# The second normalisation and the choice of experts, moved into the last attention head, on one Trainium2 core

## The chip, the cores and the metric

One core of one Trainium2 chip runs the kernel. The metric is the device time of one execution in microseconds (us); the figure for a kernel is the median of its runs.

## The reference

x is 1354 rows of 256, adj 1354 by 1354 and mostly zero. With eight heads of width 256 and eight experts, of which each row uses its best two:

```python
def attention(x, adj):                 # x normalised row by row
    q, k, v = ((x @ W).reshape(8, n, 256) for W in (Wq, Wk, Wv))
    a = softmax(where(adj == 0, -1e6, q @ k.T / 16 + adj + adj))
    a = where(adj == 0, 0, a)
    return concat_heads(a @ v) @ Wout
x = x + attention(layernorm(x), adj)
y = layernorm(x)
top, idx = top_k(y @ Wg + bg, 2)
gates = softmax(top)
h = gelu(y @ W1[e] + b1[e]);  o = h @ W2[e] + b2[e]     # for every expert e
x = x + y + sum over k of gates[k] * o[idx[k]]
```

## The kernel before, in words

Everything of float32 is computed as two float16 halves (upper and lower), with three products for each one. Each engine has a program of its own, and they meet in semaphores; the order on each engine is written out by hand.

**Attention.** The rows stand in eleven tiles of 128 (T = 11, the last with 74 rows). For each head the projections are made in fifteen groups (`project`, `project_out`), and then, for tile t, `scores(h, t)` on TensorE, `row_logits` (L770), `row_shift` (L776) and `probs_lo` (L783) on VectorE, `probs` (L592, exp) and `probs_hi` on ScalarE. The probabilities are turned by two DMA transposes that SP issues in `turn` (L365 for the upper half, L369 for the lower). `attend(h, t)` (L1182 for the upper half, L1186 for the lower) multiplies them with v, three tiles behind the scores (LAG = 3); v already holds Wout. `gather_rows` (L788 to L795) adds the result to `acc`. `stats2` (L696) takes the statistics of a finished tile in the last head.

**Between attention and experts.** Ten tiles' variances are taken together after tile 9 (`row_vars`, L702, L704), their root on ScalarE (L638), and the reciprocal in `row_scales`. `expert_inputs(t)` normalises a tile into `yn` (L713) on VectorE; ScalarE makes the upper half of `ynsp` (L656) and VectorE the lower (L814). TensorE turns each tile (L1237), ScalarE copies it to `ynT` (L659), and six small products give the gate logits of the tile in `glog_ps`. When all eleven are there (`gate_done`), VectorE adds bg (L921), takes the best eight of each row (L925) and their indices (L929), and makes one-hot rows of the two chosen (L931 to L939). TensorE counts the rows ahead of each (`rank`, L1250 to L1255). From counts to a place in a list of 29 blocks of 128 rows, one expert a block, goes VectorE's chain L942 to L968, and from there one-hot matrices `block_hot` (L971) and `row_hot` (L975); GpSimd makes `block_id` (L537). Their product (L1261) gives `token`, the row number of every place (L978, L981).

**Experts.** GpSimd gathers rows of `yn_rows` by token (L542), four blocks ahead. The first two blocks are turned on TensorE (L1270), the others by DMA (`x_turn`, L437). `w1_low` (L1022) copies part of a block's weights by a register that is read from `block_expert`. A block is `block_H`, gelu, `h_parts`, `block_O`, `y_rows`, and GpSimd adds it to `out` by an indirect DMA (L565), which needs the base rows (normalised y plus x, L667) stored before. All products made by the helper `three` have line L1096.

**Queues and memory.** Heads share one arena with the experts' data (`m` and `f` are two maps of it). Expert 0 is loaded (L400) ahead of turn 0 of the last head, 1 and 2 behind turn 10, 3 and 4 behind the last addition to `acc`, 5 to 7 between the first blocks. SP also stores `yn_rows` (L423, L424), loads b2 (L426) and stores the base rows (L432). GpSimd splits expert weights and stores them (L499) until the last head begins.

## Time and profile before

| | |
|---|---|
| median of 3 runs | 1083.86 us (1082.01 to 1084.38) |
| the profiled execution's own time | 1084.11 us |
| its span, first to last instruction | 1082.2 us |
| TensorE busy | 1030.6 us, 95% |
| VectorE busy | 682.3 us, 63% |
| ScalarE busy | 447.0 us, 41% |
| GpSimd busy | 324.3 us, 30% |

The sum of a prediction is made against the profiled execution, whose span and own time differ by 1.9 us. An engine's busy share is over the whole span; what one stretch is worth is read from the rows of that stretch.

### The profile page before, as it was taken

What the parts mean: (1) busy time and instruction counts of PE and PEld (TensorE: products, weight loads), DVE (VectorE), ACT (ScalarE), POOL (GpSimd) and SP (SyncE); (2) the same over time, 40 slices, a digit from 0 to 9 for tenths busy, and PEclk for the clock granted to TensorE, in tenths of its full rate; (3) what the DMA queues carried; (4) which work ended last, traced back from release to release, by engine and by line L of the source; (5) the groups of instructions that cost most, each with busy time, mean ns of one, the idle gap of its engine ahead of it and who ended that gap; (6) DMA issues with size and microseconds to landing.
All of it is one profiled execution on the core that took longest, in us unless ns stands there. A gap on an engine that the chain in (4) does not pass through costs nothing.

```text
span 1082.2 us, 24152 instructions
## 1 busy us (share of the span) xinstructions
PE 1030.6 (95%) x9638; PEld 823.3 (76%) x9638; DVE 682.3 (63%) x1231; ACT 447.0 (41%) x689; POOL 324.3 (30%) x226
## 2 busy tenths in 40 slices
PE   5998999999999999999999999999999975999996
PEld 5765896788668866886788679766977754999995
DVE  6898547754675477557655764576457676666664
ACT  5553334433453344334333533443344462344442
POOL 0000055206420632163225322532230002455543
PEclk9998999999999999999999999999999985999998
DMA  9664726682777278628662766377545699745452
GB/s 351 229 108 85 139 98 132 130 166 79 134 147 149 79 146 138 145 79 160 134 135 94 159 132 124 103 149 137 117 140 109 108 290 356 197 76 76 75 75 31
DMA packets 302156, 149.13 MB, mean 138 GB/s; under 512 B 271232, under 2 KB 290934, under 8 KB 300896
## 3 DMA queue, kind: packets, MB, share of 16 engines
q1 hardware_dynamic: 291872, 123.20, 51.6%
q0 software_dynamic: 10176, 24.39, 9.2%
q8 instruction: 80, 1.31, 0.5%
q14 instruction: 28, 0.23, 0.1%
HBM read 56.96 MB, written 23.61 MB: 74 GB/s over the span
## 4 chain that ended last, share of the span: by engine, by line
PE 86%; DVE 7%; DMA 4%; issue 2%; ACT 1%; POOLq 0%; POOL 0%; SPq 0%; DVEq 0%; ACTq 0%
PE ps L1096 58%; PE ps L1182 18%; PE ps L1186 9%; DMA arena<-arena 2%; DVE arena L760 1%; DVE arena L770 1%; ACT arena L574 1%; DVE arena L783 1%; DVE arena L806 1%; DMA arena<-yn_rows_dram,arena 1%; DVE arena L821 1%; DVE arena L804 0%; PE ps L1104 0%; DMA arena<-in_x_dram 0%; DMA out_dram<-arena 0%
## 5 line engine op out<-in xcount | busy, mean ns | idle before, releaser
L1096 PE MATMUL ps<-arena 128*128 128x169 f16 (+7 forms) x6570 | 710.3, 269 | 11.1 <-issue 3.1
L1096 PEld LDWEIGHTS ps<-arena 128*128 128x128 f16 (+1 forms) x6570 | 529.5, 99 | 176.4 <-issue 8.7
L1182 PE MATMUL ps<-arena 128*128 128x256 f16 (+1 forms) x1936 | 225.9, 273 | 0.4 <-DMA arena<-arena 0.4
L592 ACT ACTIVATE arena<-arena,shift 128x1354 f32<-128x1354 f32 x88 | 125.4, 1425 | 234.2 <-DVE arena L783 204.5
L1182 PEld LDWEIGHTS ps<-arena 128*128 128x128 f16 (+1 forms) x1936 | 189.0, 98 | 26.0 <-issue 0.7
L770 DVE CUSTOM_DVE_ANT_0 arena<-ps,arena 128x1354 f32<-128x1354 f32 x88 | 137.7, 1565 | 92.5 <-PE ps L1096 58.5
L783 DVE TENSOR_TENSOR arena<-arena 128x1354 f16<-128x1354 f32 x88 | 153.1, 1740 | 54.8 <-DMA arena<-arena 28.6
L492 POOL TENSOR_TENSOR arena<-arena,wscale 128x1024 f32<-128x1024 f32 x32 | 63.4, 1980 | 412.2 <-DMA arena<-in_L_ffn_W_dram 330.0
L574 ACT ACTIVATE arena<-ps 128x676 f16<-128x676 f32 (+5 forms) x139 | 102.7, 744 | 199.1 <-PE ps L1096 198.0
L821 DVE SCALAR_TENSOR_TENSOR arena<-ps,arena 128x678 f16<-128x678 f32 (+3 forms) x120 | 108.6, 915 | 108.1 <-ACT arena L574 108.0
L574 ACT ACTIVATE arena<-arena 128x1354 f16<-128x1354 f32 (+4 forms) x120 | 138.8, 1163 | 74.9 <-DMA arena<-arena 68.1
L1186 PE MATMUL ps<-arena 128*128 128x256 f16 (+1 forms) x968 | 120.2, 272 | 0.0
L675 ACT ACTIVATE arena<-ps,b1T 128x128 f32<-128x128 f32 x232 | 64.3, 377 | 106.7 <-DVE arena L1033 87.2
L1186 PEld LDWEIGHTS ps<-arena 128*128 128x128 f16 (+1 forms) x968 | 94.1, 97 | 11.8
L565 POOL DMA_INDIRECT out_dram<-arena x29 | 50.6, 1745 | 83.3 <-DVE arena L1043 42.9
L496 POOL TENSOR_TENSOR arena<-arena 128x1024 f16<-128x1024 f32 x32 | 74.2, 2319 | 2.5
L494 POOL TENSOR_TENSOR arena<-arena,zero 128x1024 f16<-128x1024 f32 x32 | 67.9, 2123 | 2.5
L795 DVE SCALAR_TENSOR_TENSOR acc<-ps,norm,acc 128x256 f32<-128x256 f32 x88 | 42.6, 484 | 31.0 <-PE ps L1186 27.6
L1040 DVE SCALAR_TENSOR_TENSOR arena<-ps,arena 128x256 f32<-128x256 f32 x29 | 12.3, 424 | 48.7 <-PE ps L1096 40.5
L1033 DVE SCALAR_TENSOR_TENSOR arena<-arena 128x512 f16<-128x512 f32 x58 | 40.2, 692 | 2.0
L542 POOL DMA_INDIRECT arena<-yn_rows_dram,arena x29 | 30.4, 1047 | 13.9 <-issue 7.9
L537 POOL TENSOR_TENSOR arena<-arena 128x319 f16<-128x319 f16 x2 | 1.6, 812 | 91.6 <-DVE arena L971 91.6
(134 smaller groups left out, 318.6 us busy)
## 6 DMA issues: line engine op xcount, KB each, us to landing
arena<-in_L_ffn_W_dram SPq DMA_DIRECT2D x32, 512.0 KB, 4.5
w_split_dram<-arena POOLq DMA_DIRECT2D x32, 512.0 KB, 5.1
arena<-w_split_dram SPq DMA_DIRECT2D x8, 2048.0 KB, 11.4
arena<-in_adj_dram SPq DMA_DIRECT2D x1, 4062.0 KB, 17.2
arena<-arena SPq DMA_TRANSPOSE x203, 3.7
arena<-in_L_gnn_Wk_dram SPq DMA_DIRECT2D x4, 512.0 KB, 6.4
arena<-in_L_gnn_Wq_dram SPq DMA_DIRECT2D x4, 512.0 KB, 8.9
arena<-in_L_gnn_Wv_dram SPq DMA_DIRECT2D x4, 512.0 KB, 12.0
```

The costliest lines, as they stand in the source:

```text
L492: gp.tensor_tensor(src, src, wscale[:].to_broadcast([P, 1024]), ALU.mult).then_inc(s["piece_scaled"], 1)
L494: gp.tensor_tensor(split_out[:, 0, :], src, zero[:].to_broadcast([P, 1024]), ALU.add).then_inc(s["piece_hi"], 1)
L496: gp.tensor_tensor(split_out[:, 1, :], src, split_out[:, 0, :], ALU.subtract).then_inc(s["stage_free"], 1)
L574: return A.activation(dst, src, ACT.Copy, scale=scale)
L592: A.activation(prob[:, 0:N], logits, ACT.Exp, bias=shift[:], scale=1.0 / HALF, accum_out=col(sums, t)).then_inc(s["exp_done"], 1)
L675: last = A.activation(hid[:, ft * P:(ft + 1) * P], flat[:, 512 * H_BANK + ft * P:512 * H_BANK + (ft + 1) * P], ACT.Gelu, bias=b1T[:, bass. ...
L770: V.tensor_tensor_reduce(logits, flat[:, 512 * S_BANK[t % 2]:512 * S_BANK[t % 2] + N], bias[:, t, :], HALF / S_LOGIT, -3.0e38, ALU.add, AL ...
L783: V.tensor_tensor(prow[:, 1, 0:N], prob[:, 0:N], prow[:, 0, 0:N], ALU.subtract).then_inc(s["p_lo"], 1)
L821: V.scalar_tensor_tensor(lo, src, scale, hi, ALU.mult, ALU.subtract).then_inc(s["proj_lo"], 1)
L1096: last = M.matmul(dst, lhs(a), rhs(b), start=start and n == 0, stop=stop and n == 2)
L1182: last = M.matmul(out_ps, probT[0:k, i % 2, 0, c * P:(c + 1) * P], vo[0:k, b, c, :], start=c == 0 and b == 0, stop=False)
L1186: last = M.matmul(out_ps, probT[0:k, i % 2, 1, c * P:(c + 1) * P], vo[0:k, 0, c, :], start=False, stop=c == T - 1)
```

## The change

The arena's maps are put in another order, so that `ynsp`, `ynT`, `yn`, `xb`, `yb`, `row_hot`, `w1_lo` and `b2bc` lie where the projections' weights were, which are free early in the last head. Expert 0 now lies over the first rows of `bias` and needs logits 0; experts 1 to 4 need all logits, 5 the last exp, 6 and 7 the last attention product. Normalisation, splits, gate products and choice are done in batches of tiles: 0 to 2 and 3 to 5 within the last head, with the root by a power on GpSimd and a Newton step, and turned by DMA; 6 and 7, 8 and 9, and 10 behind the last scores, with ScalarE's root and turned on TensorE. `yn` and the upper half are both made on ScalarE. The choice of tiles 0 to 9 and its ranks don't wait for tile 10. Integer steps of the block numbers are replaced by a float rounding with FLOOR, `block_id` is made on VectorE, and each tile's rows are stored by GpSimd. Many semaphores are merged into counters of steps. The last head's results go to other PSUM banks (`LAST_O_BANK`), so attend(7) waits for tile 6's addition and attend(8) for the logits of tile 9.

Its core as a diff (lines that only merge or rename semaphores, and the two maps, are left out):

```diff
+BATCHES = ((0, 3), (3, EARLY), (EARLY, 8), (8, T - 1), (T - 1, T))
...
@@ sync, last head @@
             sp.wait_ge(s["proj_done"], GROUPS * h + 12)
-            expert_in(0)
             for t in range(T):
                 turn(h, t)
+                if t == 0:
+                    sp.wait_ge(s["logits_done"], T * h + 1)
+                    expert_in(0)
                 if t == 2:
...
+                    sp.dma_start(b2bc, b2.partition_broadcast(P)).then_inc(s["b2_loaded"], 16)
+                if t == 7:
+                    for k in range(3):
+                        row_turn(k)
+                if t == 9:
+                    for k in range(3, EARLY):
+                        row_turn(k)
-            expert_in(1)
-            expert_in(2)
-            yn_tiles = ynsp.rearrange("p t s d -> p t (s d)")
-            for a, b in ((0, 5), (5, T)):
-                sp.wait_ge(s["ynsp_lo"], b)
-                sp.dma_start(yn_rows[a * P:b * P, :]...).then_inc(s["yn_stored"], 16)
-            sp.dma_start(yn_rows[NP:N + P, :], ...).then_inc(s["yn_stored"], 16)
-            sp.wait_ge(s["acc_done"], T * H + 1)
-            sp.dma_start(b2bc, b2.partition_broadcast(P)).then_inc(s["b2_loaded"], 16)
+            sp.wait_ge(s["logits_done"], T * H)
+            for e in range(1, 5):
+                expert_in(e)
+            sp.wait_ge(s["exp_done"], T * H)
+            expert_in(5)
             experts_in(range(3))
-            for e in range(3, 5):
-                expert_in(e)
             sp.wait_ge(s["base_ready"], T)
             for rows, view in token_rows(out, acc[:, :, :]):
                 sp.dma_start(rows, view).then_inc(s["base_stored"], 16)
+            sp.wait_ge(s["av_done"], T * H)
...
@@ gpsimd @@
-            for k in range(2):
-                pool.wait_ge(s["block_hot_ready"], k + 1)
-                gp.tensor_tensor(block_id[:, k, :, :], ...)
+            for n, (a, b) in enumerate(((0, 3), (3, EARLY))):
+                pool.wait_ge(s["var2_done"], n + 1)
+                gp.tensor_tensor(rstd[:, a:b], std[:, a:b], minus_half[:, 0:b - a], ALU.pow).then_inc(s["guess2_done"], 1)
+            for t in range(T):
+                pool.wait_ge(s["ynsp_lo"], t + 1)
+                rows = ynsp[:, t, :, :].rearrange("p s d -> p (s d)")
+                gp.dma_start(yn_rows[t * P:(t + 1) * P, :], rows).then_inc(s["yn_out"], 16)
+                if t == 0:
+                    gp.dma_start(yn_rows[NP:N + P, :], rows[0:N + P - NP, :]).then_inc(s["yn_out"], 16)
             pool.wait_ge(s["token_ready"], 1)
-            pool.wait_ge(s["yn_stored"], 48)
-            pool.wait_ge(s["gate_done"], 1)
+            pool.wait_ge(s["yn_out"], 16 * (T + 1))
...
@@ scalar, behind probs_hi of the last head @@
+                    if last and t == 6:
+                        for k in range(3):
+                            row_scaled(k)
+                            row_hi(k)
+                    if last and t == 8:
+                        for k in range(3):
+                            row_base(k)
+                    if last and t == 9:
+                        for k in range(3, EARLY):
+                            row_scaled(k)
+                            row_hi(k)
...
+            A.activation(act_dummy[:, 1:2], zero[:], ACT.Sqrt)
+            root(3, 6, 8);  row_scaled and row_hi of 6, 7;  row_base of 3 to 5
+            root(4, 8, 10);  row_scaled and row_hi of 8, 9;  row_base(6)
+            row_T_out(6);  row_T_out(7);  root(5, 10, 11);  row_T_out(8);  row_hi(10)
+            row_T_out(9);  row_T_out(10);  row_base of 7 to 10
...
@@ vector, last head, t = 6 and 9 (n = 1, 2), then 7 and 10 @@
+                    if last and t in (6, 9):
+                        row_vars("2", t - 6, t - 3, EPS * S_ACC * S_ACC)
+                    if last and t in (7, 10):
+                        row_lo(3 * (t // 3) - 6)
+                        row_lo(3 * (t // 3) - 5)
...
+                    if last and t in (6, 9):
+                        ln_newton(n, 3 * n - 3, 3 * n)
+                        ln_bias(n, 3 * n - 3, 3 * n)
+                        ln_base(n, 3 * n - 3, 3 * n)
...
@@ vector, behind the last logits @@
                 if last:
+                    row_vars("2", 6, 8, EPS * S_ACC * S_ACC)
                     gather_rows(h, T - 3)
                     stats2(T - 3)
                     probs_lo(h, T - 1)
+                    ln_root(3, 6, 8);  ln_bias(3, 6, 8)
+                    top_two(0)
+                    row_lo(6);  row_lo(7)
                     gather_rows(h, T - 2)
                     stats2(T - 2)
-                    row_vars("2", 0, T - 1, ...);  row_scales("2", 0, T - 1, 1)
-                    for t in range(5):
-                        expert_inputs(t)
+                    row_vars("2", 8, 10, EPS * S_ACC * S_ACC)
+                    ln_base(3, 6, 8)
+                    ln_root(4, 8, 10);  ln_bias(4, 8, 10)
+                    top_two(1)
+                    row_lo(8);  row_lo(9)
+                    ln_base(4, 8, 10)
                     gather_rows(h, T - 1)
...
+                    stats2(T - 1)
+                    row_vars("2", T - 1, T, EPS * S_ACC * S_ACC)
+                    ln_root(5, T - 1, T);  ln_bias(5, T - 1, T)
+                    row_scaled(T - 1);  row_lo(T - 1)
+                    top_two(2)
+                    choose(1, 0, T - 1)
+                    ln_base(5, T - 1, T)
+                    top_two(3)
+                    choose(2, T - 1, T)
...
+            place(1, 0, T - 1, rank)
+            place(2, T - 1, T, rank_last[:, 0:1, :])
+            V.tensor_scalar(padc, rank_last[:, 1, :], P // 2 - 0.5, FLOOR, ALU.add, ALU.add)
+            V.tensor_scalar(padf, padc, FLOOR, None, ALU.subtract)
+            V.tensor_tensor_scan(ends, onesr, padf, 0.0, ALU.mult, ALU.add)
+            V.tensor_tensor(base, ends, padf, ALU.subtract)
+            V.tensor_tensor(pick, one, base..., ALU.mult)
+            V.tensor_reduce(basep, pick, AX.X, ALU.add)
+            V.tensor_tensor(blockf, basep, block_e, ALU.add)
             for k in range(2):
                 V.tensor_tensor(block_hot[:, k, :, :], ..., ALU.is_equal)
+                V.tensor_tensor(block_id[:, k, :, :], block_hot[:, k, :, :], ids..., ALU.mult)
             for k in range(2):
-                for t in range(T):
-                    V.tensor_scalar(row_hot[:, k, t, :], iota_f, rowf[:, k, t:t + 1], None, ALU.is_equal)
+                rows_hot(2, k, 0, T)
...
@@ tensor, behind the last head's loop @@
-            for t in range(T - LAG, T):
-                attend(H - 1, t)
...
+            attend(H - 1, T - 3)
+            for t in range(3):
+                gates(t)
+            attend(H - 1, T - 2)
+            for t in range(3, EARLY):
+                gates(t)
+            attend(H - 1, T - 1)
+            row_T(6);  row_T(7);  row_T(8);  row_T(9)
+            for t in range(EARLY, T - 1):
+                gates(t)
+            row_T(10);  gates(10)
...
```

New functions, each in one line. `row_turn(t)`: DMA transpose of ynsp's tile t into ynT, behind ynsp_lo. `top_two(g)`: adds bg, V.max and V.max_index for the tiles of group g (0 to 2, 3 to 5, 6 to 9, 10). `choose(n, a, b)`: idxf, two one-hots, chosen. `place(n, a, b, ranks)`: pick, reduce, floor, block_e, neg_row. `ln_root`: reciprocal of ScalarE's root. `ln_bias`, `ln_base`: small per-row scales and biases. `row_T`, `row_T_out`: a tile turned on TensorE and copied by ScalarE. `row_scaled`, `row_hi`, `row_lo`, `row_base`: yn, the upper and the lower half of ynsp, and the base rows from acc. `rows_hot`: row_hot with iota_n and neg_row. EARLY is 6. `rank` counts for tiles 0 to 9 behind chosen_ready 1, `rank_last` for tile 10 and the totals behind chosen_ready 2.

## Rows read from the trace of the kernel before

**Rows 1.** The page: shares of the last chain; one group of attention products.
```profile
PE 86%; DVE 7%; DMA 4%; issue 2%; ACT 1%; POOLq 0%; POOL 0%; SPq 0%; DVEq 0%; ACTq 0%
...
L1182 PE MATMUL ps<-arena 128*128 128x256 f16 (+1 forms) x1936 | 225.9, 273 | 0.4 <-DMA arena<-arena 0.4
```

**Rows 2.** The chain of waits between attention and experts: start us, us, what.
```profile
880.22 0.49 DVE acc L795
...
888.30 0.34 PE ps L1096 x6
...
890.01 1.54 DVE arena L929 x12
...
892.33 0.26 DVE arena L939
...
893.55 0.18 DVE arena L942
...
896.47 0.89 DVE arena L971 x2
897.36 1.32 DVE arena L975 x2
...
900.44 1.75 PE ps L1261 x11
...
902.45 0.20 DVE arena L981
...
902.92 5.54 DMA arena<-yn_rows_dram,arena
...
909.79 5.30 PE ps L1096 x48
```

**Rows 3.** A window: PE, PEld, DVE, ACT, POOL busy, PEclk, DMA share, GB/s.
```profile
912.00:915.00 3.00, 3.00 (x31) 3.00 (x30) 0.00 (x0) 1.14 (x4) 0.00 (x0) 0.50 0.76 313
```

**Rows 4.** Timeline of VectorE, and the row of ScalarE's L667.
```profile
863.13 1.57 DVE L770 CUSTOM_DVE_ANT_0 arena<-ps,arena 128x1354 f32<-128x1354 f32 x1 [2.42 <-PE ps L1096]
...
871.28 1.55 DVE L783 TENSOR_TENSOR arena<-arena 128x1354 f16<-128x1354 f32 x1
...
888.95 0.85 DVE L925 MAX8 arena<-arena 128x8 f32<-128x8 f32 x11
...
907.18 0.69 DVE L1022 COPY arena<-arena 128x2048 f16 x1 [1.24 <-SPq L406]
...
L667 ACT ACTIVATE acc<-acc,base_bias,base_scale x11: 584/585/586, 891.7 to 896.6; 128x256 f32<-128x256 f32 x11
```

**Rows 5.** Timeline of TensorE: upper-half products of turns 1 and 10.
```profile
820.69 2.57 PE L1182 MATMUL ps<-arena 128*128 128x256 f16 x22
...
874.34 2.56 PE L1182 MATMUL ps<-arena 128*128 128x256 f16 x22 [0.42 <-DMA arena<-arena]
```

**Rows 6.** Timeline of SP's queue: issues of turns 0, 1, 9 and 10.
```profile
807.43 1.50 SPq L369 DMA_TRANSPOSE arena<-arena  x1
812.01 1.37 SPq L365 DMA_TRANSPOSE arena<-arena  x1
...
866.93 1.76 SPq L369 DMA_TRANSPOSE arena<-arena  x1
870.68 1.38 SPq L365 DMA_TRANSPOSE arena<-arena  x1
```

**Rows 7.** Landing of experts 0, 1 and 2, x_turn(4), all transposes; issues of L499.
```profile
DMA to landing us min/median/max: 8.8/8.8/8.8
...
DMA to landing us min/median/max: 8.5/10.9/13.4
...
DMA to landing us min/median/max: 8.1/8.1/8.1
...
arena<-arena SPq DMA_TRANSPOSE x203, 3.7
...
L499 POOL DMA_DIRECT2D w_split_dram<-arena x32: 748/751/981, 142.7 to 793.0; - x32
```

More of the change, by code:

```diff
@@ L258, in build @@
         w_loaded = [sem(f"w_loaded{c}") for c in range(12)]
+        y_turned = [sem(f"y_turned{r}") for r in range(2)]
         x_in = [sem(f"x_in{r}") for r in range(XR)]
@@ new lines, in _ @@
+            V.tensor_tensor_scan(ends, onesr, padf, 0.0, ALU.mult, ALU.add).then_inc(s["ends_step"], 1)
+            dve.wait_ge(s["ends_step"], 3)
+            V.tensor_tensor(base, ends, padf, ALU.subtract).then_inc(s["ends_step"], 1)
+            dve.wait_ge(s["ends_step"], 4)
+            dve.wait_ge(s["place_step"], 4)
+            V.tensor_tensor(pick, one, base.unsqueeze(1).unsqueeze(1).to_broadcast([P, 2, T, E]), ALU.mult).then_inc(s["base_step"], 1)
+            dve.wait_ge(s["base_step"], 1)
```

452 lines of the change are left out of this document (273 added, 179 removed).

## The prediction

> **What bounds the kernel now.** I read the page first: TensorE carries 86% of the chain that ended last, and its largest attention group has 0.4 us of idle time before it in the whole run [rows 1]. So time can only come from stretches in which TensorE stands. The page's slices show one, between the last attention product and the first expert block. I then followed the chain through it [rows 2]. The last tile's result is added to acc at 880.22, the last gate product ends at 888.64, the choice is made at 892.6, the block numbers at 896.5, token is written at 902.65, the gather lands at 908.46, and block 0's products start at 909.79. The reader should see that nearly every row is a short VectorE instruction that waits for the one before. That stretch is the whole field of this change; the 172 us of expert blocks behind it, and the heads ahead of the last, keep their instructions. The twelve steps from L942 to the one ahead of L971 take 2.92 us [rows 2], 0.24 each; I count 0.21 for those of 8 to 22 columns and 0.35 for those of 160 to 176.
>
> **The sum** is made against the profiled execution, whose own time of 1084.11 us is its span and 1.9 us around it; it stands 0.25 us above the median of 1083.86. A measurement here can tell 0.2% (2.2 us) from nothing.
>
> **A. Start of the last head.** Expert 0's load moves from before the first turn to behind it. In the trace that turn's second transpose is issued at 807.43 and the issue lasts 1.5 us; the load would follow at 808.95. The next turn is issued at 812.01 [rows 6] on the same queue. What a transpose costs behind a load is bounded by two rows. A turn lands in 3.7 us where nothing is ahead of it; the one row transpose that the trace has behind an expert's load took 8.1 [rows 7], 3.8 after that load would have landed. Expert 0 itself took 8.8 [rows 7], so here it lands near 817.7, the transpose near 821.4, and the product that needs it starts at 820.69 [rows 5]: 0.7 us of stall. Lower bound 0 (the load of 2 MB may take the 4.9 us by which a second load lands after a first one, 13.4 less 8.5 [rows 7], behind the first turn's landing at 811.1: transpose at 819.8); upper bound 2.9 (8.8 us counted from 811.1). I take 0.7, the row of the same load. Later turns have over 4 us in hand; b2bc's megabyte, moved behind turn 2, lies ahead of turn 3, which lands about when its product wants it: nothing in the sum, 1 us in the range.
> The Trainium skill (DMA: Bandwidth & Descriptors, Anatomy of one DMA) gives 2.0 us and bytes over 436 GB/s for one DMA; an estimate by it is 6.8 us for this load, 815.8 for its landing and no stall. The row of 8.8 us had a store beside it, so it speaks against the page only in part.
>
> **B. From the last scores to tile 10's result.** The new work in the last head (three bn_aggr, four Newton steps, biases, splits, in two batches) lies in VectorE's gaps, of 2.4 us a tile before L770 [rows 4], and adds six ACTIVATEs of 0.5 us in two of ScalarE's; no product waits for it. Behind it three row transposes stand on SP between turn 9 and turn 10. One costs 1.2 to 1.8 us of issue, as turns do [rows 6]; turn 10 is therefore issued at 872.3 to 873.5 in place of 870.68, and attend(10) starts near 876.1 to 877.2 in place of 874.34 [rows 5]. The six tiles' gate products of 0.34 us [rows 2] fit in front of it. It ends at 879.8 to 880.9. VectorE is later. From probs_lo(10), which ends at 872.8 [rows 4]: root and bias 0.4; top_two(0) 1.0; then it waits for ScalarE, which makes yn and its upper half for two tiles in four ACTIVATEs of 0.5 us each (L667's eleven start within 4.9 us, and one alone takes 0.58 [rows 4]), to 875.3; row_lo(7) 0.35; gather_rows(9), statistics, variances 1.9, to 877.6; base, root and bias 0.65; ScalarE's four again, 2.1; row_lo(9) 0.4; base 0.2; and 0.4 ahead of the addition: it starts at 881.4, where it was at 880.22. So +1.2. Bounds: 0 (attend(10)'s early end, VectorE free) and +2.5 (ScalarE's rows at 0.58, two late semaphores).
>
> **C. From tile 10's result to token.** Before: 902.65 less 880.22 is 22.4 us. After, by the same rows: statistics to variance 1.35. Root, bias, splits of tile 10 on three engines, while ScalarE's copies, counted at the same 0.5 us, bring in tiles 6 to 9, to gates(9): 2.3. top_two(2) for four tiles: 0.3, four MAX8 of 0.08 (0.85 for 11 [rows 4]) and four index searches of 0.14 (1.54 for 11 [rows 2]), 1.25 in all. choose(1) 0.95, as L931 to L939. base 0.2. top_two(3) 0.55, choose(2) 0.7. place(1) 1.2 and place(2) 0.85: five steps each, of 0.35 at 160 columns and 0.2 at 16. ends to base, four steps of 0.21: 0.8. pick, reduce, blockf 1.0. block_hot and block_id four steps of 0.45 (0.89 for two [rows 2]) with their waits, 1.9: block_id comes over from GpSimd, and costs VectorE 0.9. rows_hot 22 at 0.165 (1.75 for 11 [rows 2]) 3.65; the first two had taken 1.32 [rows 2], while GpSimd made block_id, and that 1 us goes. Token's product and two steps 0.8. Together 17.5, so **-4.9**. Rank's 24 small products hide behind top_two(3) and choose(2), all but the last three, 0.3 us, which I count in place(1). Bounds: -6.5 (waits between engines fully overlapped, a later root hidden) and -3.0 (every step 0.03 us dearer over some 60 steps).
>
> **D. From token to block 0.** Unchanged at 7.1 us. The gather is bound to GpSimd's queue and needs all twelve row stores. The last is issued at about 884.5; an issue of the same kind takes 0.75 to 0.98 us [rows 7] and its landing can take ten more before token is there. Behind token, w1_low and the value loads ahead of it end at 907.87 [rows 4], 5.2 us later whatever the gather does; with the copy of 0.4 us behind them a faster gather gives 1.3 at most. TensorE is granted 0.50 of its clock at 912 to 915 [rows 3], the level of 1.2 GHz, after it had stood; it will still have stood some 12 us before block 0, so the 5.30 us of its first 48 products stay.
> By the Trainium skill (SBUF — State Buffer, the "DVE blocks DMA" trap) a DMA of GpSimd can find the shared port taken by VectorE and go from 0.62 to 3.1 us. That would put the last store's issue 2.1 us later and leave the sum as it is; it is why the stores' place on this queue gets no credit and why a late store keeps part of the slow case's chance.
>
> Moved loads: experts 1 to 5 are issued in a row from about 877, where before only two were. The 172 us of blocks are some 21 us for each of eight experts, so 6 and 7, issued as before behind the first blocks' transposes, are never late. Base rows go out earlier and free the queue. Nothing in the sum.
>
> **Sum:** 1084.11 + 0.7 + 1.2 - 4.9 = **1081.1 us**, own range 1079.3 to 1082.7.
>
> **Rivals.**
> *Backlog, slower.* Experts 1 to 5 and the base rows are 12 MB asked for at once. The first landed 8.5 us after its issue and the next 4.9 later [rows 7]: expert 5 lands near 905.6, base rows and row stores (3 MB) near 909 to 912. If the gather's packets, or the last row store's, have to stand behind these, it lands there in place of 904.4; block 0 starts 1 to 4 us after 909.79, not 3.0 before. Time 1086.5. It decides once the first gather takes over 8.5 us. For it: the DMA engines are full already, at 5.54 us for a gather of 64 KB [rows 2]. Against it: in those 5.54 us two experts and the base store were in flight too. Chance 0.13.
> The Trainium skill (DMA: Bandwidth & Descriptors, Queues, rings and completion order) says that a DMA engine takes turns between queues packet by packet; by that the gather would stay near 5.5 us however long SP's queue is. I hold the chance low for the row's sake.
> *Turns starve in the last head, no change.* Expert 0, b2bc and six row transposes share the turns' queue: A at its upper bound of 2.9 with 1 for b2bc, B as forecast: 1084.3; with B at 0, 1083.1. Against it: expert pieces lie between turns in all heads, and TensorE waited 0.4 us for turns in all of the run. Chance 0.17.
> *More comes off, faster.* C at -6.5 and B at 0.5 give 1078.8; a clock that stays up would halve the 5.30 us and add 2.6. For it: my C charges each wait in turn. Chance 0.20.
> *It doesn't do what it says*: row splits of the early tiles could still finish behind attend(10). Their inputs are done a turn or more before it, so this is only part of B. No chance of its own.
> The forecast keeps 0.50.
>
> **Numbers.** The forecast's own range puts 0.2 of it above 1081.7, so faster by over 0.2% has 0.40 + 0.20 less 0.02; within it 0.10 and most of the starved case, 0.26; slower 0.16. The range 1077.8 to 1084.9 leaves out the backlog and the far end of the faster case.
>
> **What would show it.** Right: no row of yn work for tiles 0 to 5 behind 872; acc's addition of tile 10 near 882; token near 900, 17 to 18 us behind it; 7 us from token to the first of 48 half-clock products; a stall under 1 us before the product of turn 1. Wrong: more than 2 us of DMA wait on L1182 in the last head, a gather of over 8 us, GpSimd's stores ending behind token, or VectorE idle for more than 3 us between tile 10's result and token.

## The result, and the profile after it

| | before | after |
|---|---|---|
| median of 20 runs each, same chip | 1082.88 us (1079.96 to 1084.79) | 1085.04 us (1083.77 to 1088.09) |
| ratio to before | | 1.0023, 95% interval 1.0015 to 1.0032 |
| the profiled execution's span | 1082.2 us | 1082.4 us |

The change makes the kernel slower by 2.2 us in the median, where 1081.1 was forecast. The two spans are equal only by chance: the first product group of the last head starts at 813.64 in the profiled execution of before and at 810.32 in that of after, and over all profiled executions of this study, of whichever kernel, that start lies between 809.2 and 817.3. What stands behind it repeats: the two kernels profiled once more gave 66.57 and 72.67 us where the first profiles had 66.58 and 72.70. So the comparison goes by stages counted from that point ("a0"), and not by span. Turns, tiles and functions have the names of the sections above; attend(10) is tile 10's attention product:

| stage (us) | before, twice | after, twice | difference | forecast |
|---|---|---|---|---|
| a0 to tile 10's addition to acc | 66.58, 66.57 | 72.70, 72.67 | +6.1 | +1.9 (A and B) |
| addition to token's last step | 22.23, 22.23 | 16.82, 16.82 | -5.4 | -4.9 (C) |
| token to block 0's first product | 7.34, 7.34 | 8.64, 8.42 | +1.2 | 0 (D) |
| block 0's first product to the end | 172.41, 172.35 | 173.92, 173.90 | +1.5 | 0 |

The stages add up to 3.4 us, the timed runs to 2.2 (1.6 to 3.5 by the interval).

**The chain of waits of after**, start, us and what, answers to [rows 2]:

```profile
871.91 4.59 DMA arena<-arena
...
876.63 4.85 PE ps L1333 x22
...
883.02 0.49 DVE acc L871
...
887.14 0.66 DVE arena L937 x5
...
894.31 0.49 DVE arena L1117
...
895.73 0.18 DVE arena L967
...
896.04 1.74 PE ps L1444 x11
...
899.84 0.20 DVE arena L1127
...
900.31 6.83 DMA arena<-yn_rows_dram,arena
...
908.48 4.76 PE ps L1242 x48
```

From the addition at 883.02 to token at 899.84 the chain is what was forecast: the index searches of four tiles instead of eleven (L937, 0.66 us in place of 1.54), block_id now on VectorE (L1117), one 0.18 us step ahead of token's product where [rows 2] has 1.32. But the chain no longer comes out of VectorE's work at the top. It comes from a transpose (871.91, 4.59 us), and attention products that take 4.85 us where [rows 5] has 2.56.

**SP's queue in after**, start, us, what, answers to [rows 6]:

```profile
852.75 4.63 SPq L431 DMA_TRANSPOSE arena<-arena  x3
...
866.81 5.00 SPq L431 DMA_TRANSPOSE arena<-arena  x3
871.91 1.42 SPq L383 DMA_TRANSPOSE arena<-arena  x1
```

Turn 10 (L383 at 871.91) goes 61.59 us behind a0; before, it went 870.68 - 813.64 = 57.04 behind it. The three row transposes of tiles 3 to 5 (L431) occupy the queue for 5.00 us just ahead of it.

**TensorE in after**, in the same stretch, answers to [rows 5] (in brackets the idle time ahead of a group and its releaser):

```profile
867.33 2.56 PE L1333 MATMUL ps<-arena 128*128 128x256 f16 x22
870.89 1.38 PE L1337 MATMUL ps<-arena 128*128 128x256 f16 x11 [0.99 <-DMA arena<-arena]
873.12 0.60 PE L1242 MATMUL ps<-arena 128*128 128x8 f16 x18 [0.86 <-DMA arena<-arena]
876.63 4.85 PE L1333 MATMUL ps<-arena 128*128 128x256 f16 x22 [2.90 <-DMA arena<-arena]
```

**Windows of after** (PE, PEld, DVE, ACT, POOL busy, PEclk, DMA share, GB/s), answer to [rows 3]:

```profile
872.00:874.00 2.00, 0.87 (x21) 0.52 (x18) 1.72 (x14) 1.19 (x3) 0.00 (x0) 1.00 0.75 142
874.00:876.00 2.00, 0.00 (x0) 0.00 (x0) 1.37 (x5) 2.00 (x5) 0.91 (x2) 0.74 1.43 160
...
878.00:880.00 2.00, 2.00 (x12) 1.34 (x10) 1.23 (x11) 2.00 (x5) 0.36 (x1) 0.50 0.89 373
```

TensorE waits 0.99, 0.86 and 2.90 us close together; its granted clock falls from 1.00 to 0.50, the level of 1.2 GHz, while it stands, and the 22 products that matter run at that level: 4.85 us instead of 2.56. In the kernel before it had waited 0.42 us there. So the clock adds another 2.3 us to the wait of 2.90.

VectorE, in the kernel before, came to tile 10's addition without idle time, 2.1 us after the product's end (878.11 to 880.22). Now it waits for the product:

```profile
883.02 0.48 DVE L871 SCALAR_TENSOR_TENSOR acc<-ps,norm,acc 128x256 f32<-128x256 f32 x1 [2.22 <-PE ps L1337]
```

Counted from a0 the product ends 8.1 us later than before (72.6 for 64.5), and the 2.1 us of slack leave 6.1 of them for the stage.

### The profile page after: what moved, and what is told of

Same layout as the page of the kernel before. It is cut to its first block, busy times and chain, and to the rows that moved or that the text cites. A ratio compares the mean times of both kernels' runs of the same rounds, so it can differ in the third digit from the quotient of the medians.

```text
span 1082.4 us, 24230 instructions
## 1 busy us (share of the span) xinstructions
PE 1027.7 (95%) x9625; PEld 819.6 (76%) x9625; DVE 687.1 (63%) x1260; ACT 451.8 (42%) x695; POOL 331.7 (31%) x239
## 4 chain that ended last, share of the span: by engine, by line
PE 82%; DVE 6%; DMA 5%; issue 3%; ACT 2%; SPq 1%; POOLq 0%; POOL 0%; ACTq 0%; DVEq 0%
PE ps L1242 57%; PE ps L1333 17%; PE ps L1337 8%; DMA arena<-arena 4%; ACT arena L606 1%; DVE arena L846 1%; DVE arena L836 1%; SPq L431 1%; DMA arena<-yn_rows_dram,arena 1%; DVE arena L882 1%; DVE arena L973 1%; DVE arena L880 0%; DVE arena L859 0%; PE ps L1444 0%; DMA out_dram<-arena 0%
## 5 line engine op out<-in xcount | busy, mean ns | idle before, releaser
L1242 PE MATMUL ps<-arena 128*128 128x169 f16 (+7 forms) x6570 | 707.9, 268 | 13.8 <-issue 4.5
L606 ACT ACTIVATE arena<-ps 128x676 f16<-128x676 f32 (+5 forms) x133 | 98.8, 749 | 202.2 <-PE ps L1242 198.2
L606 ACT ACTIVATE arena<-arena 128x1354 f16<-128x1354 f32 (+3 forms) x109 | 134.3, 1238 | 69.3 <-DMA arena<-arena 64.5
L526 POOL DMA_DIRECT2D w_split_dram<-arena x32 | 24.3, 761 | 9.5 <-POOL arena L523 9.5
```

Of the source, the lines that this page charges most:

```text
L606: return A.activation(dst, src, ACT.Copy, scale=scale)
L1242: last = M.matmul(dst, lhs(a), rhs(b), start=start and n == 0, stop=stop and n == 2)
```

## The experiments

Diffs are against the changed kernel unless said otherwise. Ratios are to the kernel before, with 95% intervals.

### Is the difference real, and which stages repeat (r_after, r_before)

Both kernels again, with nothing edited.

> The changed kernel, unaltered, for the noise between profiled executions. In the first profile it was 3.3 us ahead of the kernel before when the last head's first attention product began, although nothing ahead of that differs in work; it then lost 2.0 of that up to block 0 and 1.5 in the expert blocks. If the lead is chance, attend(0) of the last head starts within a few us of 810.3 with no fixed sign and the median stays about 2 us above the kernel before. If the lead belongs to the new placing of the arena, it is seen again at 810 to 811. The stall ahead of the product of turn 10 (2.9 us) and its half clock (4.85 us for 22 products) should be there again, as should the gather of about 6.8 us.

> The kernel before, unaltered, profiled once more. Its last head's first attention product began at 813.64 in the only profile so far; five profiles of kernels with the new arena have it at 809.2 to 813.6. If the early part varies by chance alone, it may lie anywhere from 809 to 814. By stage, counted from that product, the kernel before should repeat itself: 66.6 us to tile 10's addition, 22.2 to token, 7.3 to block 0, 172.4 to the end, each within 0.5.

Measured: 1085.76 us, ratio 1.0026 (1.0012 to 1.0040), for the changed kernel; 1083.56, ratio 0.9997 (0.9977 to 1.0017), for the kernel before. The stages are those of the table above. The difference is real, the stages repeat within 0.25 us, and two profiles have to be counted from a0 to be compared.

### The row transposes behind turn 10 (e1)

```diff
-                if t == 9:
-                    for k in range(3, EARLY):
-                        row_turn(k)
+            for k in range(3, EARLY):
+                row_turn(k)
...
-            for t in range(3, EARLY):
-                gates(t)
             attend(H - 1, T - 1)
+            for t in range(3, EARLY):
+                gates(t)
```

(top_two(1) moves behind row_lo(10) with them, so the edit takes it and three tiles' gate products out of the way of tile 10 as well.)

> The three row transposes of tiles 3 to 5 are issued behind turn 10 instead of ahead of it; their gate products go behind attend(10), and top_two(1) in front of top_two(2). Theory 1 (SP's queue holds turn 10 back): its upper transpose is issued when probs_hi(10) ends, near 869.6 in place of 871.9, lands in 3.6 in place of 4.6, attend(10) starts near 873.3 in place of 876.6 and at full clock (2.57 us for 22), tile 10's addition is then set by VectorE near 880, not 883.0; top_two(1) costs 0.7 behind it; net 2 to 2.5 us faster than the changed kernel. Theory 2 (ScalarE's late exp of tile 10 is what counts): turn 10 gains little, under 1 us in all. Theory 3 (the loss is in the gather and the expert blocks alone): the time stays within 0.5 us.

SP's queue in e1:

```profile
868.55 1.39 SPq L383 DMA_TRANSPOSE arena<-arena  x1
...
871.69 4.15 SPq L431 DMA_TRANSPOSE arena<-arena  x3
```

The timeline of TensorE in e1, at attend(10):

```profile
872.26 4.20 PE L1332 MATMUL ps<-arena 128*128 128x256 f16 x22 [2.32 <-DMA arena<-arena]
```

Turn 10 goes at a0 + 59.34 (868.55 - 809.21) in place of 61.59, and needs 3.71 us to its product in place of 4.72. The product ran in 4.20 us, not at full clock as expected, for TensorE still waited 2.32 ahead of it. The stage shrinks from 72.70 to 69.37, token to block 0 grows to 9.00, and token comes 0.4 later in its own stage. Timed: 1084.76 us, 1.0019 (1.0004 to 1.0033): less than the stage promises, and the interval does not part it from the changed kernel. The queue order, with the two small moves that go with it, is shown as a cause of 3.3 us in the stage. top_two(1) has no visible part in them: VectorE takes 10.0 us from probs_lo(10) to the addition without it (868.60 to 878.58), and was ready after 9.9 with it (870.94 to 880.80). At the level of the whole kernel only part of the 3.3 is seen.

### ScalarE freed ahead of exp(10) (e2), and both (e3)

```diff
-                        for k in range(3, EARLY):
+                        for k in range(3, 5):
                             row_scaled(k)
                             row_hi(k)
+                    if last and t == 10:
+                        row_scaled(5)
+                        row_hi(5)
```

> row_scaled(5) and row_hi(5) are moved behind probs_hi(10), so that ScalarE doesn't wait for ynsp_lo(4) ahead of exp(10). Theory 1 (SP's queue): probs_hi(10) ends 1.4 us earlier, near 868.2, but turn 10 still stands behind three row transposes, the last of which now waits for tile 5's split; turn 10 is issued within 0.7 us of 871.9 and the time is that of the changed kernel within 0.7 us. Theory 2 (ScalarE's wait): turn 10 and the kernel gain 1.4 us.

> Both edits: row transposes 3 to 5 behind turn 10, and row_scaled(5), row_hi(5) behind probs_hi(10). With SP's queue free, ScalarE's wait is next: turn 10 should be issued 1.3 us earlier than with the first edit alone (58.0 us behind the last head's first attention product, in place of 59.3), and tile 10's addition 1.0 to 1.3 us earlier (68.1 to 68.4 in place of 69.4). If VectorE alone sets that addition by now, it gains nothing.

e2 alone: turn 10 at a0 + 63.01, 1.4 later than in the changed kernel; stage 74.47, 1.8 longer; ratio 1.0024 (1.0010 to 1.0037). e3: stage 71.00, 1.6 longer than e1's; 1.0019 (1.0006 to 1.0032). In the stage both expectations miss; only e2's whole time, equal to the changed kernel's, is as its first theory had it. VectorE in e3 shows why:

```profile
871.15 0.43 DVE L926 TENSOR_TENSOR arena<-arena 128x256 f16<-128x256 f32 x1 [2.14 <-ACT arena L652]
```

row_lo(5) stands in VectorE's program ahead of probs_lo(10), and now waits 2.14 us for the yn that was moved behind exp(10) on ScalarE. The wait changed engines and grew. In e2 the same wait is 2.02 us.

### TensorE kept busy through the wait (e_keep_busy)

```diff
+            for n in range(50):
+                M.matmul(ps[:, 5, 0:P], ident16[:], ident16[:], start=True, stop=True)
             attend(H - 1, T - 1)
```

The 50 products are additional work, into a bank that nobody reads.

> Fifty extra products of 128 columns, written to a PSUM bank that nobody reads, between the gate products of tiles 3 to 5 and attend(10), where TensorE waits 2.9 us for turn 10. They change no wait. If the half clock in attend(10) comes from TensorE having stood, the granted clock stays 1.00 there, its 22 products take 2.6 us in place of 4.85, tile 10's addition comes near 880.9 in place of 883.0, and the kernel is about 2 us faster than the changed kernel. If the clock isn't what counts, the extra products gain nothing or cost up to 0.5 us.

The timeline of TensorE in this kernel:

```profile
877.09 2.95 PE L1414 MATMUL ps<-ident 128*128 128x128 f16 x50
880.19 2.56 PE L1333 MATMUL ps<-arena 128*128 128x256 f16 x22
```

Its windows, with the columns of those above (PEclk is the third from the end):

```profile
878.00:880.00 2.00, 2.00 (x37) 1.87 (x34) 1.44 (x5) 1.90 (x4) 1.08 (x2) 1.00 1.23 119
880.00:882.00 2.00, 1.85 (x18) 1.66 (x18) 1.70 (x16) 0.87 (x3) 0.00 (x0) 1.00 1.16 285
```

The clock stays at 1.00, attend(10) is back to 2.56 us, and the stage is 70.80, that is 1.9 less. Useless work in an idle engine gave back 1.9 of the 2.3 us that the clock had taken; the rest is hidden by VectorE, which now comes to the addition (884.37) without idle time. But token to block 0 grows to 9.64 us, from 8.64 and 8.42, and takes over half of the gain back. Timed: 1084.49, 1.0015 (1.0003 to 1.0027), which is not parted from the changed kernel.

### A third place for yn (e10)

```diff
-                if t >= 2:
+                if t >= 2 and t != 5:
                     act.wait_ge(s["ynsp_lo"], t - 1)
-                A.activation(yn[:, t % 2, :], acc...
+                A.activation(yn5 if t == 5 else yn[:, t % 2, :], acc...
```

with e1's edits; yn5 lies over xT, which is free then.

> Row transposes 3 to 5 behind turn 10 as before, and tile 5's yn in a third buffer, so that ScalarE need not wait for VectorE's split of tile 3 ahead of exp(10), and VectorE's order is left alone. Moving tile 5's ScalarE work behind probs_hi(10) had made VectorE wait 2.1 us and cost 1.6; here that wait doesn't arise. Turn 10 is issued 58.0 us behind the last head's first attention product (59.3 with the first edit alone), tile 10's addition comes at 67.9 to 68.4 (69.4 with the first edit alone, 72.7 in the changed kernel, 66.6 in the kernel before).

In the changed kernel row_scaled(5) waited 1.28 us for yn's second place, and exp(10) behind it on ScalarE:

```profile
865.77 0.60 ACT L648 ACTIVATE arena<-acc,rbias,rstd 128x256 f32<-128x256 f32 x1 [1.28 <-DVE arena L924]
```

Without that wait turn 10 goes at a0 + 58.02 (871.75 - 813.73), as expected. Its product doesn't gain by it. The timeline of TensorE in e10:

```profile
876.69 4.04 PE L1333 MATMUL ps<-arena 128*128 128x256 f16 x22 [2.19 <-DMA arena<-arena]
```

That is a0 + 62.96, where e1 has 63.05, since the transpose now took 4.8 us to its landing, and 3.6 in e1. The stage stays at 69.32, where 67.9 to 68.4 was expected; its bound is elsewhere. The timeline of VectorE in e10:

```profile
867.18 1.57 DVE L859 TENSOR_TENSOR arena<-arena 128x1354 f16<-128x1354 f32 x1 [1.06 <-DMA arena<-arena]
...
873.16 1.57 DVE L859 TENSOR_TENSOR arena<-arena 128x1354 f16<-128x1354 f32 x1 [0.46 <-DMA arena<-arena]
...
881.14 0.42 DVE L924 TENSOR_TENSOR arena<-arena 128x256 f16<-128x256 f32 x1 [1.16 <-ACT arena L653]
882.13 0.42 DVE L924 TENSOR_TENSOR arena<-arena 128x256 f16<-128x256 f32 x1 [0.56 <-ACT arena L653]
...
883.05 0.48 DVE L871 SCALAR_TENSOR_TENSOR acc<-ps,norm,acc 128x256 f32<-128x256 f32 x1
```

The timeline of ScalarE in e10:

```profile
880.02 0.60 ACT L648 ACTIVATE arena<-acc,rbias,rstd 128x256 f32<-128x256 f32 x1 [0.43 <-DVE rbias L904]
```

The addition at 883.05 has no idle time ahead of it: tile 10's product is ready, and VectorE comes to it late, behind ScalarE's second group of four ACTIVATEs. That is the bound that the prediction had named for the whole stage. Timed: 1083.36 us, 1.0000 (0.9985 to 1.0015): with both edits the kernel is as fast as the one before. What the second edit adds to e1 is in no stage, and the intervals of the two overlap; from a0 to its end e10's profile takes 269.7 us, e1's 269.0, before 268.6 and the changed kernel 272.1.

### The loads beside the gather (e6, e7)

e6 issues experts 6 and 7 on ScalarE's queue behind the last attention product. e7 is the changed kernel with only experts 1 and 2 behind turn 10, and issues 3 to 7 on ScalarE's queue once the first two gathers are there (x_turn(2) to x_turn(6) then go ahead of SP's waits for these experts):

```diff
-            for e in range(1, 5):
+            for e in range(1, 3):
                 expert_in(e)
...
+            act.wait_ge(x_in[1], 16)
+            for e in range(3, 8):
+                A.dma_start(we[:, e, :]..., w_split[e * P:(e + 1) * P, :, :])
```

> The changed kernel with the loads of experts 6 and 7 issued by ScalarE, on its own queue, as soon as the last attention product is done, not by SP between the first row transposes. Theory A (the 1.5 us that the expert blocks are longer come from x_turn(4), which stands on SP's queue behind expert 7 and lands 0.8 us late): the gap ahead of block 4 goes, and from block 0 to the end it takes 173.1 or less in place of 173.9. Theory B (a longer backlog of loads slows the gather): 14 MB are now asked for ahead of the gather in place of 10, and token to block 0 takes 1 to 4 us more than 8.4. If queues share by turns, it stays within 0.7 of 8.4.

> The changed kernel with experts 3 to 7 held back until the gather of block 1 has landed, and then issued in a row on ScalarE's queue. The gather now meets only experts 1 and 2 and the base rows. If the backlog is what made it 6.8 us, it takes 3.5 to 5 us, and token to block 0 is 6.6 to 7.1 (bound by w1_low) in place of 8.4; the expert blocks take 173.1 or less. If the gather is slow for another reason (the row stores, GpSimd's issue), it stays at 6.5 or more. If the row transposes suffer from sharing the DMA engines with the loads, gaps of over 1 us show in the first six blocks.

The timeline of TensorE where block 0's x has come, idle time ahead of it in brackets. In before:

```profile
908.51 0.61 PE L1270 MATMUL ps<-ident,arena 128*128 128x128 f16 x4 [6.32 <-DMA arena<-yn_rows_dram,arena]
```

In the changed kernel:

```profile
907.18 0.61 PE L1453 MATMUL ps<-ident,arena 128*128 128x128 f16 x4 [7.61 <-DMA arena<-yn_rows_dram,arena]
```

In e6:

```profile
915.38 0.61 PE L1454 MATMUL ps<-ident,arena 128*128 128x128 f16 x4 [9.61 <-DMA arena<-yn_rows_dram,arena]
```

And in e7:

```profile
903.79 0.61 PE L1449 MATMUL ps<-ident,arena 128*128 128x128 f16 x4 [3.57 <-DMA arena<-yn_rows_dram,arena]
```

The first gather's landing takes 2.8 us with the early loads landed (e7), 5.5 in before, 6.8 in the changed kernel (6.6 in its repeat) and 8.8 with seven loads issued (e6); token to block 0 is 6.02, 7.34, 8.5 and 10.64. The five loads of the changed kernel are still landing beside it (durations of issue in ns, then us to landing, least, median and most):

```profile
L418 SPq DMA_DIRECT2D arena<-w_split_dram x5: 446/484/827, 875.1 to 877.5; - x5
...
DMA to landing us min/median/max: 9.1/19.7/29.3
```

The last lands near 906.8, the gather at 907.14. So loads in flight do price the gather, in steps of 1.3 to 2.7 us, where b1, with the loads of before, took 6.05 and shows a spread of 0.5; and at 6.02 the next bound shows, w1_low. This is also where the edits above lost part of their gain: token comes 25 us behind the first of these loads in the changed kernel, 20 in e1, e3 and e10 and 23 in e_keep_busy, and token to block 0 takes 9.0 to 9.6 there. Which of loads, base rows and row stores counts most was not tried one by one. Timed: e6 1088.03, 1.0046 (1.0029 to 1.0062). In e6 the wait that the changed kernel has ahead of block 4 (0.83 us) is gone, as its theory A had it, but the blocks take 174.32, not 173.1: a wait of 1.63 us now stands ahead of block 2, whose transpose landed 8.5 us after its issue.

e7 is worse by far, 1103.15, 1.0191 (1.0162 to 1.0220); its blocks take 191.90 us. The timeline of TensorE in e7:

```profile
936.52 28.09 PE L1238 MATMUL ps<-arena 128*128 128x128 f16 x360 [17.36 <-issue]
```

The issues of DMAs in e7 from 905 to 940 (count, KB each, median us to landing):

```profile
arena<-w_split_dram ACTq DMA_DIRECT2D x5, 2048.0 KB, 18.9
arena<-yn_rows_dram,arena POOLq DMA_INDIRECT x3, 8.2
arena<-arena SPq DMA_TRANSPOSE x2, 24.4
```

A transpose that x_turn issued on SP at 911.89 landed 24.4 us later, while the five loads from ScalarE's queue ran, and block 2 waited for it; the median of all transposes is 3.7 [rows 7]. Another queue is no protection. The Trainium skill (DMA: Bandwidth & Descriptors, Queues, rings and completion order) has each DMA engine take turns between queues packet by packet. A reader could expect from it that a small transfer beside a long one is spared; in this trace it was not.

### Three loads held, on SP's queue (e12, e11, e13)

```diff
-            for e in range(1, 5):
+            for e in range(1, 3):
                 expert_in(e)
...
+            for j in range(2, 7):
+                x_turn(j)
+                expert_in(j + 1)
+                if j > 2:
+                    experts_in((j,))
```

e12 is this alone; e11 adds e10's edits; e13 is e11 with the 50 products ahead of attend(10).

> The changed kernel with the held loads alone (experts 1 and 2 behind turn 10, 3 to 7 behind x_turn(2) to x_turn(6)); attention as in the changed kernel. Theory A: a0 to tile 10's addition 72.7 as in the changed kernel, token to block 0 7.0 to 7.8 instead of 8.5, blocks 172.5 to 173.0 instead of 173.9, so 1.5 to 2.5 us less than the changed kernel: 1082.6 to 1083.6, ratio to before 0.9998 to 1.0008. Rival B: only the gather gains, ratio 1.0010 to 1.0018. Rival C: ratio 1.0025 or more, with a DMA wait of 1 us or more ahead of one of blocks 3 to 7.

> The changed kernel with e10's edits (row transposes behind turn 10, third place for yn), and in addition only experts 1 and 2 load behind turn 10; experts 3 to 7 load one by one on SP's queue behind x_turn(2) to x_turn(6), so that two loads and the base rows fly beside the gather, as in the kernel before. Theory A (loads in flight price both the gather and the blocks' surplus): token to block 0 falls from the 8.4 to 9.0 of the seven-load kernels to 7.0 to 7.8; no wait ahead of block 4 above 0.3 us; expert blocks 172.5 to 173.0 instead of 173.4 to 174.1; the attention stage stays at 69.3, so that the whole is 1080.0 to 1081.5, ratio to before 0.9975 to 0.9990. Rival B (the surplus of the blocks has nothing to do with the loads: another arena layout, other order of SP): token to block 0 falls, the blocks stay at 173.4 to 174.1, ratio 0.9985 to 1.0000. Rival C (a load that SP issues between transposes holds the next transpose): a wait for DMA of 1 us or more ahead of one of blocks 3 to 7, blocks above 174.5, ratio above 1.0005.

> e11 with 50 products of nothing ahead of attend(10) (2.9 us on an idle TensorE, to a bank that nobody reads). In e10 the third product group of attend(10) ran 4.04 instead of 2.56 us, yet VectorE's addition was set by VectorE's own backlog. Theory (VectorE and ScalarE bound the stage there): the granted clock stays 1.00, attend(10) takes 2.56, and the stage a0 to tile 10's addition stays within 0.3 us of e11's 69.3; ratio as e11 within its interval. Rival (the clock still costs, as it did in the changed kernel, where the same products brought 1.9): the stage falls to 67.8 to 68.5, and later choices and block 0's first products shorten a little too; ratio 0.0010 to 0.0015 below e11's.

All three have token to block 0 at 6.02, with a gather of 2.8 to 2.9 us, but for the rest rival C holds, and by more than it had said: 1.0135 (1.0117 to 1.0153), 1.0081 (1.0063 to 1.0098) and 1.0063 (1.0044 to 1.0081). The timeline of TensorE in e12:

```profile
939.12 5.47 PE L1237 MATMUL ps<-arena 128*128 128x128 f16 x72 [2.44 <-SPq L424]
948.74 6.90 PE L1237 MATMUL ps<-arena 128*128 128x128 f16 x72 [4.16 <-SPq L424]
959.94 23.97 PE L1237 MATMUL ps<-arena 128*128 128x128 f16 x288 [4.30 <-issue]
```

These three waits make 10.9 us; the blocks take 187.74 us in place of 173.9. L424 is experts_in, where SP reports a load as landed. The queue's order is not all of it. The chain of waits in e12, just ahead of the last of the three:

```profile
930.88 15.05 DMA out_dram<-arena
...
948.93 8.28 DMA arena<-yn_rows_dram,arena
```

An addition into out takes 15.05 us and a gather 8.28, on GpSimd's queue, which no load shares. How the 10.9 divides was not tried. Against this way of holding them, issuing all loads early costs 2.5 us at the gather (8.5 against 6.02) and saves 13.8 behind it. The kernel before also holds loads back, 3 and 4 to the last addition and 5 to 7 to the places between blocks, and pays neither: 7.34 and 172.4. The changed kernel with that order of loads was not tried.

With e13 the other question is answered: the clock is kept, attend(10) takes 2.57 us in place of e11's 3.67, and the stage goes from 69.32 to 68.94. Even these 0.4 stand ahead of the idle products: probs_lo(10) starts at a0 + 59.05 in place of 59.43, and the addition follows it by 9.89 us in both. The clock, worth 1.9 us in the changed kernel, is worth nothing to the stage where VectorE and ScalarE bound it.

### Loads between the turns (e9, e8)

Experts 1 and 2 behind turns 3 and 6 of the last head, in memory that is free by then; e8 has e10's edits too.

```diff
+                if t in (3, 6):
+                    sp.wait_ge(s["logits_done"], T * h + t + 1)
+                    expert_in(t // 3)
```

> The changed kernel with experts 1 and 2 loaded within the last head, behind turns 3 and 6 (they lie over the first seven tiles of bias, whose logits are done by then), on SP's queue; all other loads as they are. So 6 MB instead of 10 are asked for behind turn 10, and they and the base rows are through before token. Backlog theory: the gather takes about 2.9 us as it did with nothing beside it, and token to block 0 is 6.0 to 6.3 (bound by w1_low), not 8.4 to 8.6. The turns that stand behind a load land 2 to 4 us later, with no product waiting, as with expert 0: the stretch to tile 10's addition stays at 72.7 within 0.7. Rival: loads between turns cost the attention what they save, 1 to 3 us more in that stretch. Median about 2 us under the changed kernel's by the first.

> The two edits above together: row transposes behind turn 10, third yn buffer, experts 1 and 2 loaded within the last head. If the stages add up: 68.1 to tile 10's addition, 17.3 to token, 6.1 to block 0, 173.4 to the end, 264.9 in all from the last head's first attention product; 271.8 in the changed kernel and 268.5 in the one before. So 3 to 4 us faster than the kernel before, ratio 0.996 to 0.997. If the turns behind the early loads come late enough to hold a product, or a load drifts into the gather, it gives back 1 to 3 of that and is equal to the kernel before.

e9: the stage takes 82.40 us, the whole 1092.47, 1.0094 (1.0071 to 1.0116). e8: 79.29, 1088.19, 1.0055 (1.0035 to 1.0075). The timeline of TensorE in e9:

```profile
842.02 2.56 PE L1336 MATMUL ps<-arena 128*128 128x256 f16 x22 [1.28 <-DMA arena<-arena]
868.09 4.88 PE L1336 MATMUL ps<-arena 128*128 128x256 f16 x22 [4.79 <-DVE acc L874]
```

Behind the first of the two loads the product waits 1.28 us. Behind the second it waits 4.79, and then runs at the low clock; here the releaser is tile 6's addition, for which the change made attend(7) wait, and VectorE came late to it since it waited itself for ScalarE (4.39 us) and ScalarE for a transpose (5.0 us). So a late turn is passed on through three engines. The gather gained what was expected, token to block 0 is 6.02 us in e9 and 6.43 in e8, and the loss ahead of it was about four times the gain (9.7 and 10.0 us against 2.5 and 2.6). The main theory of both expectations misses. That expert 0 costs nothing behind turn 0 doesn't carry over to later places.

### block_id on VectorE, in the kernel before (b1)

Against the kernel before, only:

```diff
-                gp.tensor_tensor(block_id[:, k, :, :], block_hot[:, k, :, :], ...)
+                V.tensor_tensor(block_id[:, k, :, :], block_hot[:, k, :, :], ...)
```

> The kernel before with only block_id moved from GpSimd to VectorE. Forecast working: VectorE's two extra products cost 0.9 to 1.0 us, and the first two row_hot steps, which had taken 1.32 us while GpSimd computed, take 0.35, so 1.0 comes back: tile 10's addition to token stays at 22.2 within 0.2. If GpSimd's work did not slow VectorE, it is 0.9 us longer.

The chain of waits in b1:

```profile
893.24 0.51 DVE arena L967
...
893.77 0.49 DVE arena L970
894.26 0.41 DVE arena L967
...
894.69 0.49 DVE arena L970
895.18 0.18 DVE arena L974
```

The two block_id steps (L970) cost VectorE 1.0 us, and the first row_hot behind them is 0.18 us where [rows 2] has 1.32 for the two that ran beside GpSimd. The stage is 22.29 against 22.23, the time 1081.47, 1.0000 (0.9987 to 1.0013). The two amounts cancel, as the sum had them.

## Why the prediction was wrong, point by point

**C, the addition to token: right.** -5.4 measured, -4.9 forecast, from steps taken one by one from [rows 2] and [rows 4]. b1 shows the one exchange in it that could be tried alone.

**A, the start of the last head: a harmless miss.** 0.7 forecast, none measured: the product of turn 1 at 817.36 has no wait ahead of it, its turn having landed 6.9 us after its issue. The load's 8.8 us was right, it took 8.6 (8.9 in the repeat). Too dear were the 3.8 us that a transpose was to take behind the load's landing: it landed 1.3 behind it (815.6 and 814.3). The Trainium skill (DMA: Bandwidth & Descriptors, Anatomy of one DMA) had, as an estimate, 6.8 us for the load and no stall; the trace agrees on the stall and not on the 6.8. The section's fit is for DMAs that GpSimd issues, and this load is SP's.

**B, from the last scores to tile 10's result: the step that failed.** +1.2 was forecast and about 6 came. The forecast had attend(10) end at 879.8 to 880.9 and "VectorE is later"; in the run VectorE waited 2.22 us for attend(10). Four things made it:

- The forecast had turn 10 issued 872.3 to 873.5 in place of 870.68, 1.6 to 2.8 later. It was 4.55 later: 57.04 us behind a0 in before, 58.02 in e10, 59.34 in e1, 61.59 in after. So 2.25 comes from the three row transposes ahead of it (e1), 1.3 from the wait for yn's second place in front of exp(10) (e10, which didn't bring the product forward), and 1.0 from what stays; in e10 SP's queue is idle ahead of turn 10, which goes as soon as ScalarE ends probs_hi(10).
- The "no product waits for it" was false. The six ACTIVATEs were counted by their durations, 0.5 us each, and without the two-place buffer that ties ScalarE to VectorE's row_lo, which stands behind probs_lo. With row_lo in that place, the third tile of a batch had to wait for one of the two places.
- The transpose of turn 10 took 4.72 us to its product, 3.66 in before. It had three others just ahead of it, and 3.71 without them in e1; but e10 has 4.94 without them too, so this cause stays open.
- TensorE's clock. The prediction spoke of it only ahead of block 0. The waits of 0.99, 0.86 and 2.90 us brought it to 0.50 and made attend(10) 2.3 us longer; e_keep_busy shows 1.9 us of the stage to be that alone.

The bound that B was computed by, VectorE and ScalarE at 881.4, was right in its place and hidden: it sets the end once the rest is mended, at a0 + 69.3 (e10), 2.7 above before. The forecast's own 1.2 for it is 67.8, so it too was 1.5 short. The steps were sized well: from the start of probs_lo(10) to the addition 10.1 us were forecast, and 9.9 came (873.16 to 883.05). What was missed is that probs_lo(10) starts late, at a0 + 59.4 in place of 57.6. The traces let it be followed: the first three row transposes hold SP's queue for 4.63 us (852.75), so turn 8 goes at a0 + 47.2 where before has 44.9, and VectorE waits for a transpose ahead of probs_lo(9) and again ahead of probs_lo(10), 1.06 and 0.46 us in e10. No run moved these three.

**D, token to block 0: +1.2 instead of 0.** The reason given, that two experts and the base store had flown beside the gather before, did not hold for five. This is the *Backlog* case in kind, and not in size: its threshold of 8.5 us was passed only in e6 (8.8), and the changed kernel's 6.8 cost 1.2 us, not 4. The sentence that a faster gather would give 1.3 at most is confirmed by e7, e9, e11, e12 and e13: 7.34 less 6.02. The 5.30 us of the first 48 products were to stay; they took 4.76, 0.5 less.

**The expert blocks: +1.5 instead of 0, cause open.** A wait of 0.83 us ahead of block 4 is the largest single piece, and it doesn't explain the 1.5: it appeared in the second profile of the kernel before (1.08), whose blocks took 172.35 even so, and it is 0.20 in e10, whose blocks take 174.06. Holding the loads costs so much in other places that e11 to e13 don't tell whether the loads have a part in it. It stays open.

**The rivals.** *Turns starve in the last head* came nearest: a wait of 2.90 us for DMA on attention's products was its sign, and the first sign of being wrong that the prediction lists. But it looked for it at the head's start, by expert 0 and b2bc, where nothing waited; the place was the end, and the cause the row transposes. The range ended 0.1 us below the measured median. It treated the late turn as a matter of waiting alone.

## What to carry to other kernels

When small work is moved ahead of the last step of a pipeline, write down for each queue and each engine what it places in front of that step, buffers' reuse included; here three transposes put one place too early, and the lower clock behind the wait that they made, took back most of what a shorter tail of 5.4 us had given. A new wait of TensorE is to be priced with the work behind it at the lower clock, and filling the wait with idle products is a cheap test of that. Loads issued in one block ahead of a stage of small transfers cost a little once (1.2 us here); held back and put between those transfers they cost more in each form that was tried here (6.6 to 15.7 us more from a0 to the end than the same kernel without it). The kernel before has experts 5 to 7 in such places too, and its longest wait there is 1.08 us.

## What the runs showed of the hardware

- Transfers on different queues disturb each other strongly: 24.4 us for a transpose on SP's queue beside five 2 MB loads on ScalarE's (e7), against 3.7. A gather took 2.8, 5.5, 6.8 and 8.8 us by what was in flight (e7, before, changed, e6).
- The start of the last head varies by up to 8 us between profiled executions, and the stages behind it by 0.1 to 0.2. Spans of single profiles can't be compared for a change of this size.
- A transpose of one tile costs SP mostly 1.2 to 1.8 us of issue, and up to 3.5 behind expert 0's load in the changed kernel; three in a row 3.9 (e9) to 5.3 (e2).
- Two VectorE instructions (row_hot) took 1.32 us beside a tensor_tensor of GpSimd (before), and 0.18 was the first of them without it (b1).
- ScalarE's load of a function table took 1.28 us each time.
